# Cross-attention with a feed-forward block: K and Q prepared one batch further ahead, tiles spread, maxima eight steps ahead

### What does this kernel compute?

```python
q  = layer_norm(transpose(zt_prev + pos))          # [B, 512, 256]
kv = layer_norm(transpose(za + pos))
Q, K, V = split(q @ Wq), split(kv @ Wk), split(kv @ Wv)
attn = einsum('bhqd,bhkd->bhqk', Q, K) / sqrt(16)
ctx  = einsum('bhqk,bhkd->bhqd', softmax(attn), V)
r = ctx @ Wo + q
h = layer_norm(r)
out = transpose(gelu(h @ W1 + b1) @ W2 + b2 + r)
```

### What was edited?

K and Q are transposed out, split and projected two batches ahead of the scores instead of one, and these tiles stand one at a time in the table. All four V tiles of a batch are made in the batch before, into a new buffer `v_next`, and GpSimd copies them to `v_ones`. The maxima run eight steps ahead instead of seven, and their transposes and placements move up with them. The order of the queues of SyncE, GpSimd and VectorE follows. More tiles are made before the first batch.

```diff
-    LEAD = KC + 3
+    LEAD = KC + 4
-    A_AT = {(0, 2): [("v", 0, 2), ("v", 0, 3)],
-            (1, 1): [("t_out", 1, "k", 0), ("t_out", 1, "k", 1)],
-            (1, 3): [("t_out", 1, "q", 0), ("t_out", 1, "q", 1)],
-            (3, 1): [("proj", 1, "k", 0)], (3, 3): [("proj", 1, "k", 1)],
-            (4, 2): [("proj", 1, "q", 0)], (5, 1): [("proj", 1, "q", 1)],
-            (5, 3): [("t_in", 2, "k", 0)], (6, 2): [("t_in", 2, "k", 1)],
-            (7, 1): [("t_in", 2, "q", 0)], (7, 3): [("t_in", 2, "q", 1)],
-            (13, 3): [("v", 1, 0)], (15, 3): [("v", 1, 1)]}
-    D_AT = {(1, 1): [("max", 0, 1)], (5, 1): [("max", 0, 2)], (9, 1): [("max", 0, 3)], (13, 1): [("max", 1, 0)],
+    A_AT = {(1, 3): [("v", 1, 0)],
+            (2, 2): [("t_in", 2, "k", 0)], (3, 1): [("t_in", 2, "k", 1)],
+            (3, 3): [("t_in", 2, "q", 0)], (4, 2): [("t_in", 2, "q", 1)],
+            (5, 1): [("v", 1, 1)], (5, 3): [("v", 1, 2)],
+            (6, 2): [("t_out", 2, "k", 0)], (7, 1): [("t_out", 2, "k", 1)], (7, 3): [("v", 1, 3)],
+            (8, 2): [("t_out", 2, "q", 0)], (9, 1): [("t_out", 2, "q", 1)],
+            (12, 2): [("proj", 2, "k", 0)], (13, 3): [("proj", 2, "k", 1)],
+            (14, 2): [("proj", 2, "q", 0)], (15, 3): [("proj", 2, "q", 1)]}
+    D_AT = {(0, 2): [("max", 0, 1)], (4, 2): [("max", 0, 2)], (8, 2): [("max", 0, 3)], (12, 2): [("max", 1, 0)],
...
+    A_START += [("t_in", 1, n, half) for n in "kq" for half in range(2)]
     A_START += [("proj", 0, n, t) for t in range(CT) for n in "kq"]
-    A_START += [("t_in", 1, n, half) for n in "kq" for half in range(2)]
-    A_START += [("v", 0, c) for c in range(2)]
+    A_START += [("v", 0, c) for c in range(KC)]
+    A_LEAD = {2: [("t_out", 1, "k", t) for t in range(CT)], 3: [("t_out", 1, "q", t) for t in range(CT)],
+              5: [("proj", 1, "k", t) for t in range(CT)], 6: [("proj", 1, "q", t) for t in range(CT)]}
...
                     fill_stack(b, NG - 1)
                     if not first:
                         store_pv(b - 1, NG - 1)
-                    if not first:
                         load_ctx(b - 1)
-                    if not last:
-                        spill_q(b + 1)
-                    if not first:
                         spread_inverse(b - 1)
                     store_pv(b, 0)
                     if not last:
                         fill_stack(b + 1, 0)
+                    if load_more:
+                        load(b + 3, "k")
                     if not first:
                         load_q(b - 1)
-                    if load_more:
-                        load(b + 3, "k")
-                        load(b + 3, "q")
-                    store_pv(b, 1)
                     if not last:
                         fill_stack(b + 1, 1)
+                    store_pv(b, 1)
+                    if load_more:
+                        load(b + 3, "q")
+                    if spill_more:
+                        spill_q(b + 2)
+                    if not last:
                         fill_stack(b + 1, 2)
+                    store_pv(b, 2)
                     if not first:
                         store_r(b - 1)
-                    store_pv(b, 2)
...
+                def place_v(b):
+                    for c in range(KC):
+                        if not zero(b):
+                            wait_apart(pool, pv_made, b * STEPS - KC + c + 1)
+                        wait_apart(pool, a_taken, a_upto("v", b, c))
+                        pool.tensor_copy(v_ones[:, c, :, 0:D],
+                                         v_next[:, c, :].rearrange("p (h d) -> p h d", d=D)).then_inc(v_copied, 1)
...
                 def batch(b, first=False, tokens_more=True, load_more=True):
-                    ln_split(b + 1, "k")
-                    ln_split(b + 1, "q")
+                    if not first:
+                        place_v(b)
                     kq_split(b + 1)
+                    if tokens_more:
+                        tokens(b + 2)
                     if first:
                         split_ffw_weights()
                     else:
                         ctx_split(b - 1)
                     if tokens_more:
-                        tokens(b + 2)
+                        ln_split(b + 2, "k")
+                        ln_split(b + 2, "q")
                     if load_more:
                         add_pos(b + 3, "k")
                         add_pos(b + 3, "q")
...
-                    act.activation(v_ones[:, c, :, 0:D],
-                                   a_tile("v", b, c)[:, 0:C].rearrange("p (h d) -> p h d", d=D), ACT.Copy
-                                   ).then_inc(a_taken, 1)
+                    act.activation(v_next[:, c, :], a_tile("v", b, c)[:, 0:C], ACT.Copy).then_inc(a_taken, 1)
...
-                        if s % KC == 0 and s:
-                            take_pv(b, s // KC - 1)
-                        if s == 0 and not zero(b):
-                            take_pv(b - 1, NG - 1)
-                        if s % KC == 1 and s + 3 < STEPS:
-                            place_max(b, (s + 3) // KC)
-                        elif s % KC == 1 and left > 1:
+                            if s % KC == 0 and j == context_after(s):
+                                if s:
+                                    take_pv(b, s // KC - 1)
+                                elif not zero(b):
+                                    take_pv(b - 1, NG - 1)
+                        if s % KC == 0 and s + KC < STEPS:
+                            place_max(b, (s + KC) // KC)
+                        elif s % KC == 0 and left > 1:
                             place_max(b + 1, 0)
...
-                STATS = {(6, 2): (("k", 0), ("k", 1)), (7, 1): (("k", 2), ("k", 3)),
-                         (8, 2): (("q", 0), ("q", 1)), (9, 1): (("q", 2), ("q", 3))}
-                MEANS = {(7, 3): "k", (9, 3): "q"}
-                INVERT = (4, 2)
+                STATS = {(3, 1): (("k", 0), ("k", 1)), (3, 3): (("k", 2), ("k", 3)),
+                         (4, 2): (("q", 0), ("q", 1)), (5, 1): (("q", 2), ("q", 3))}
+                MEANS = {(4, 0): "k", (5, 3): "q"}
+                INVERT = (3, 1)
```

More of the change, by code:

```diff
@@ L89, in lead @@
         return (b, q) if q < STEPS else (b + 1, q - STEPS)
-    a_order = list(A_START)
+    a_order = A_START + [tile for q in range(LEAD) for tile in A_LEAD.get(q, ())]
     d_order = []
@@ L194, in xattn_kernel @@
         v_ones = sb("v_ones", [P, KC, H, 2 * D])
+        v_next = sb("v_next", [P, KC, C])
         probs = sb("probs", [P, 2, HG, T])
@@ L243, in xattn_kernel @@
         stacked = [sem(f"stacked{g}") for g in range(NG)]
+        v_copied = sem("v_copied")
         mx_hi = sem("mx_hi")
@@ L403, in store, with batch @@
                                  ).then_inc(out_stored, DMA)
-                def batch(b, first=False, last=False, load_more=True):
+                def batch(b, first=False, last=False, load_more=True, spill_more=True):
                     fill_stack(b, NG - 1)
@@ L439, in _ @@
                              allow_slow_non_contiguous=True).then_inc(ffw_weights, DMA)
-                for g in range(NG - 1):
-                    fill_stack(0, g)
+                fill_stack(0, 0)
+                fill_stack(0, 1)
                 spill_q(0)
@@ L444, in _ @@
                 load(2, "q")
+                fill_stack(0, 2)
+                spill_q(1)
                 batch(0, first=True)
@@ L448, in _ @@
                 batch(B - 3, load_more=False)
-                batch(B - 2, load_more=False)
+                batch(B - 2, load_more=False, spill_more=False)
                 sp.wait_ge(r_stored, (B - 2) * DMA)
@@ L452, in _ @@
                 load_r(1, 1)
-                batch(B - 1, last=True, load_more=False)
+                batch(B - 1, last=True, load_more=False, spill_more=False)
                 load_r(2, 0)
@@ L497, in ln_split @@
                 def ln_split(b, n):
-                    last_read = ("v", b - 1, KC - 1) if n == "k" else ("proj", b - 1, "q", CT - 1)
-                    wait_apart(pool, a_made, a_upto(*last_read))
+                    wait_apart(pool, a_made, a_upto("proj", b - 1, n, CT - 1))
+                    if n == "k":
+                        wait_apart(pool, a_made, a_upto("v", b - 1, KC - 1))
                     for t in range(CT):
@@ L584, in _ @@
                 tokens(1)
+                place_v(0)
+                ln_split(1, "k")
+                ln_split(1, "q")
                 add_pos(2, "k")
@@ L591, in _ @@
                 batch(B - 2, tokens_more=False, load_more=False)
+                place_v(B - 1)
                 ctx_split(B - 2)
@@ L642, in take_v @@
                     if not zero(b):
-                        act.wait_ge(pv_made, b * STEPS + c + 1 - KC)
+                        act.wait_ge(v_copied, (b - 1) * KC + c + 1)
                     act.wait_ge(a_made, a_upto("v", b, c))
-                    act.activation(v_ones[:, c, :, 0:D],
```

(28 more changed lines are left out.)

### Where does the old version spend its time?

One profiled execution on the slowest core, in us unless ns is written; L12 is line 12 of the kernel. 1 busy time (PEld: TensorE's weight loads), 2 busy tenths in 40 slices (PEclk: granted clock), 3 DMA queues, 4 the chain that ended last, 5 costly groups with the idle time before them and its releaser, 6 DMA issues.

```text
span 1363.5 us, 26047 instructions
## 1 busy us (share of the span) xinstructions
PE 1195.2 (88%) x6656; PEld 646.0 (47%) x6656; DVE 936.2 (69%) x1870; ACT 847.0 (62%) x1574; POOL 561.2 (41%) x644
## 2 busy tenths in 40 slices
PE   4698888989888889888989898989897886999998
PEld 3343444444444444444444444444443334788887
DVE  6676777777777767777777777777776744566664
ACT  3175766666666756665757576756675765566764
POOL 4363627263636453645454535353623013122221
PEclk9598999999999989998989898989998997999999
DMA  4727474656555564656565646564655622222221
GB/s 139 140 42 116 97 150 127 108 134 102 140 98 145 92 151 83 148 87 149 86 152 84 154 80 152 85 153 80 124 97 109 117 80 73 86 69 92 77 77 62
DMA packets 75408, 147.76 MB, mean 108 GB/s; under 512 B 15984, under 2 KB 19568, under 8 KB 73328
## 3 DMA queue, kind: packets, MB, share of 16 engines
q1 hardware_dynamic: 70080, 145.27, 49.3%
q10 hardware_dynamic: 5296, 2.11, 0.6%
HBM read 53.49 MB, written 42.47 MB: 70 GB/s over the span
## 4 chain that ended last, share of the span: by engine, by line
PE 58%; DMA 15%; ACT 8%; SPq 6%; issue 6%; DVE 4%; ACTq 2%; POOL 0%; DVEq 0%; POOLq 0%
PE pv_ps L1058 14%; PE a_bank L1047 8%; PE a_bank L996 8%; DMA stacks<-m_both 6%; SPq L341 6%; DMA stacks<-parts 5%; PE d_bank L1037 5%; PE d_bank L1024 5%; ACT probs L655 4%; PE a_bank L1115 4%; PE pv_ps L1136 2%; PE a_bank L1004 2%; PE d_bank L1136 2%; ACT pv_sb L671 2%; PE a_bank L1120 2%
## 5 line engine op out<-in xcount | busy, mean ns | idle before, releaser
L779 DVE TENSOR_REDUCE neg_max<-d_bank 128x1 f32<-128x512 f32 x1024 | 651.9, 683 | 214.5 <-PE d_bank L1037 211.3
L655 ACT ACTIVATE probs<-a_bank 128x512 f32<-128x512 f32 x1024 | 552.5, 606 | 264.6 <-PE a_bank L1047 230.5
L1037 PE MATMUL d_bank<-stacks 48*128 48x512 f32 x1024 | 388.8, 481 | 54.7 <-DMA stacks<-parts 49.4
L1047 PE MATMUL a_bank<-stacks 50*128 50x512 f32 x1024 | 373.7, 456 | 17.4 <-DMA stacks<-m_both 15.0
L1058 PE MATMUL pv_ps<-probs,v_ones 128*32 128x512 f32 x2048 | 285.6, 631 | 57.0 <-ACT pv_sb L671 35.2
L1047 PEld LDWEIGHTS a_bank<-stacks 50*128 50x128 f32 x1024 | 171.9, 194 | 206.7 <-ACT probs L655 103.5
L1037 PEld LDWEIGHTS d_bank<-stacks 48*128 48x128 f32 x1024 | 173.1, 196 | 87.0 <-issue 48.2
L502 POOL CAST ln_parts_k<-ln_k 128x512 fp32r<-128x512 f32 x30 | 18.4, 614 | 288.9 <-ACT ln_k L630 235.2
L1058 PEld LDWEIGHTS pv_ps<-probs,v_ones 128*32 128x32 f32 x2048 | 41.5, 109 | 149.8 <-ACT probs L655 98.7
L714 ACT ACTIVATE stacks<-a_bank,b_col 128x512 fp32r<-128x512 f32 x64 | 44.2, 691 | 70.0 <-PE a_bank L1120 69.6
L1024 PE MATMUL d_bank<-ctx_parts,w_split_o 128*128 128x512 f32 x192 | 69.4, 510 | 9.6 <-POOL ctx_parts L534 9.6
(11 more groups left out here) (111 smaller groups left out, 1598.0 us busy)
## 6 DMA issues: line engine op xcount, KB each, us to landing
stacks<-parts SPq DMA_DIRECT2D x384, 128.0 KB, 4.6
ctx_scratch<-pv_sb SPq DMA_DIRECT2D x64, 256.0 KB
kv_in<-in_ctx_dram SPq DMA_DIRECT2D x16, 512.0 KB, 6.1
x_in<-in_x_dram SPq DMA_DIRECT2D x16, 512.0 KB, 8.0
q_scratch<-ln_q SPq DMA_DIRECT2D x16, 512.0 KB, 5.7
ctx_raw<-ctx_scratch SPq DMA_DIRECT2D x32, 256.0 KB
inv_sum<-inv_scratch SPq DMA_DIRECT2D x32, 256.0 KB
q_res<-q_scratch SPq DMA_DIRECT2D x16, 512.0 KB, 5.1
```

Source lines behind the costliest of these rows:

```text
L655: act.activation(probs[:, s % 2, j, :], a_tile("sc", b, s, j)[:, :], ACT.Exp, scale=SCALE).then_inc(a_taken, 1)
L779: dve.tensor_reduce(neg_max[:, g % 2, column(j ^ 1, c):column(j ^ 1, c) + 1], d_tile("mx", b, q, j)[:, :], AX_X, ALU.max, negate=True).the ...
L1037: pe.matmul(ps[:, :], q_rows[:, c * P:(c + 1) * P], k_rows, start=True, stop=True).then_inc(d_made, 1)
L1047: pe.matmul(ps[:, :], k_rows[:, c * P:(c + 1) * P], q_rows, start=True, stop=True).then_inc(a_made, 1)
```

### How fast was the old version?

| | |
|---|---|
| median of 3 runs | 1366.53 us (1358.98 to 1369.58) |
| profiled execution, its own time | 1365.34 us |
| its span in the trace | 1363.5 us |
| TensorE (PE) busy | 1195.2 us, 88% |
| VectorE (DVE) busy | 936.2 us, 69% |
| ScalarE (ACT) busy | 847.0 us, 62% |
| GpSimd (POOL) busy | 561.2 us, 41% |
| mean granted TensorE clock | 0.938 |

### What happened to the run time?

Slower: a run takes 4.1% more time than it did.

The changed kernel takes 1425.1 us (median of 4 runs, 1412.59 to 1430.26) against 1365.12 us before (4 runs): ratio 1.0406, 95% interval 1.0358 to 1.0454. The profiled execution's span grew from 1363.5 to 1420.0 us, and the mean granted clock of TensorE fell from 0.938 to 0.900.

A forecast was written before the change was run, and what follows sets the result against it. TensorE was taken to set the batch loop's pace. Fourteen batches give 68 us less, the longer start costs about 10 back, leaving about 58 us less: 1308 us, range 1278 to 1350.

The forecast's parts named there:

- a wait that vanishes: Next batch's first-group row maxima waiting for the stack copied from split K and Q: 2.74 us, 49.4 us whole run, should vanish.
- about 6 us a batch back from the clock: TensorE's slow stretch after the wait for the stack, about 12 us long, should go, saving about 6 us per 70 us batch.
- the forecast's fear: V copies or the split on GpSimd come late behind the DMA queue, so TensorE waits 2 us more per batch.
- the strongest way to slower: Late V copies or split on GpSimd cost 3 us times 14, making about 1408 us; slower was given 0.07.
- The longer start: About 9 us of tiles moved ahead of the batch loop, costing about 10 us back.
- The mean batch before: Batch loop: a mean batch of 69.4 us was to become 64.5 us, 68 us less over fourteen batches.

### Why was the prediction wrong?

**The main cause.** The prediction said 1308 us and a wait that vanishes; 1425.1 us was measured, 4.06% slower. The changed kernel runs into the round trip of the softmax sums through DRAM: the context of the last group is stored, its sums loaded back, inverted on VectorE, stored and spread, with all the transfers in SyncE's queue between the last stack of one batch and the first stack of the next. Taken out (other numbers are inverted and spread, as many transfers), with GpSimd kept off VectorE's small split of the last group's maxima in both kernels, it changed the time from 1407.31 to 1348.18 us: 59 us. These are 59 of the 77 us between the changed kernel's 1425.1 and this time, which is 1.6% faster than the kernel before; the rest is the second cost below. Taking the round trip out of the kernel before changed next to nothing (1366.38 us, ratio 0.9958).

**The step that failed.** The prediction let the first group's stack go out after step 4 of the batch, land about 9 us later and be there when step 8 wants it; the round trip ahead of it in SyncE's in-order queue, and VectorE's wait for the sums, were put at nothing. Only GpSimd's split of K and Q was thought to hold the stack. In the changed kernel the stack was issued 23.0 us after the batch's first exponential and landed after 34.6 us, a fill of 11.6 us and not 9 (means of batches 1 to 12). Step 4 would have ended after 17.2 us without VectorE's wait, and TensorE is ready for the stack after 27.8 us where nothing else stops it (both read where the inversion is back at step 4 and GpSimd is kept off the splits; 36.1 us in the kernel before). So the change had the stack wanted 8.3 us earlier and delivered it only 4.0 us earlier.

**Why it was hidden before.** The load of the sums goes out about 15 us after the last stack's first issue, in either kernel (15.4 and 14.9 us), and they land 15.5 and 15.1 us after the batch's first exponential. Before, steps 0 to 3 held eight tiles of transposes and projections and took 17.8 us, and VectorE came to the sums after 19.6 us, when they were there. The change left four of those tiles, the steps took 12.8 us, and it moved the inversion from step 4 to step 3 as well: VectorE came after 10.95 us and stood in front of the sums (72.0 us of waiting over the run), and TensorE stood behind VectorE's maxima. The 5.1 us gained in steps 0 to 3 came back as 5.5 us in step 4.

**What followed from it.** The wait for the stack was to vanish; it stayed at 34.9 us of 49.4 and moved from step 9 to step 8. So there were two waits in a batch, 3.42 and 1.37 us in one batch read in order of time, each with a slow clock behind it (a context product took 1.94 us at a granted clock of 0.50, and 1.07 at 1.00). The forecast had counted about 6 us a batch back from the clock; the mean granted clock fell from 0.938 to 0.900.

**The inversion's place is not the whole of it.** Put back to step 4 alone, the time was 1428.17 us: VectorE's wait went, and TensorE waited 3.9 us a batch for the stack instead. With GpSimd kept off the splits as well, it was 1412.55 us and 6.9 us a batch. The other way round, the inversion moved to step 3 in the kernel before made 1371.04 us, ratio 1.0007: VectorE waited 1.75 us a batch there, and the longer steps had room for it.

**What was right.** In the kernel before, the stack did wait for GpSimd's split of K and Q (SyncE waited up to 4.4 us for it), and taking the round trip out there changed next to nothing. The V copies on GpSimd, the forecast's fear, were not waited for by TensorE in any of its long waits; the strongest way to slower that it named (1408 us) was near in time by luck and wrong in what waits. The longer start was put at 10 us and measured 7.1.

**A term that was mis-sized.** The mean batch before was taken as 69.4 us, from windows of about 70 us; counted by steps it is 67.19. The 140 us window held 732 matmuls, and a batch has 352: it was 2.08 batches. At 64.5 us a batch the most that fourteen batches could have given was 38 us, not 68. With both costs out, a batch took 65.59 us, near the 64.5 of the forecast, and the kernel 1348.18 and not 1308. Steps 10 to 15, which now hold the projections, went from 21.4 to 24.1 us, which the sum had not charged at all; that the projections did it was not tried alone.

**A second cost, smaller.** With the GpSimd work moved, the cast in VectorE's split of the last group's maxima (128x16) ran beside GpSimd's work and took 1.42 us in the mean instead of 0.23. Two waits that keep GpSimd off it made the changed kernel 1407.31 us, some 14 to 18 us less. With the round trip gone but not these waits, the cast took 5.87 us and hid nearly the whole gain (1417.61 us).

**Still open.** Without the round trip and with GpSimd kept off, TensorE still waited 3.8 us a batch for the first stack, which goes out on time and takes 13.4 us to land, among other transfers in the queue. Which of them holds it was not tried. The 9.1 us behind the start of the last batch were read from the trace only: its step 4 lasts 17.6 us (2.8 before), and in it TensorE waits 4.1 us for a stack and 7.3 us behind VectorE, which stands 12.2 us in front of the sums.

### What carries over to other kernels?

Before work is taken out of a stretch, ask what else that stretch was covering: a serial chain through DRAM keeps its own length (here the sums landed about 15 us into the batch in both kernels), and shorter steps only reach it sooner. Compare when a transfer lands with when its user is ready, and move both in the sum. When a transfer is late, read the whole in-order queue ahead of its issue, not only the data that it waits for. And count the period in instructions or steps, not by the width of a window.

### What did the runs show of the hardware?

A VectorE cast of 128x16 between SBUF tensors took 0.17 to 0.18 us where it met no GpSimd instruction, and 5.49 us while GpSimd ran one instruction after another; the reductions from PSUM just ahead of it kept their 0.65 us (1.29 for two). With GpSimd made to wait, the cast was back at 0.17 us in three kernels. The Trainium skill, page "SBUF — State Buffer", section "Who interferes with whom", says that a cast in VectorE's two-port mode and GpSimd share one pair of ports, and that the later of the two is blocked until the first finishes. The trace agrees that it is a block and not a slowdown in proportion: the long cast ended within 0.03 us of the end of a GpSimd instruction; in which mode the cast ran no run shows. It differs in that the cast stayed blocked over several GpSimd instructions in a row and not over one. How many varied: in the changed kernel the same cast got through after two of them in eleven batches (about 0.87 us) and after nine in one (7.47 us).

Six stack copies of 128 KB took 5.07 us to issue on SyncE where nothing had been issued for 8.7 us, and 7.64 us right behind the loads of the round trip (one batch of the changed kernel). In the mean of batches 1 to 12 the first of these fills took 9.3 us from its first issue to its last landing, and the second 11.6. The load of the sums, which waits for the 256 KB store behind such copies, was issued 9.4 us after that store (495.38 to 504.78; 8.2 us before the change, 468.62 to 476.85).
